# Writing the second bias of a gated edge layer into its PSUM bank by ScalarE instead of adding it by a matmul

## The diff under test

The bias `b2` is loaded into all 128 partitions in float32. At the start of the gated stage two matmuls of zeros write each of the two core banks once. In every step ScalarE copies `b2` into the step's core bank, once VectorE has read that bank's message of two steps before; both `W2` products then accumulate onto it, and the product with ones is gone. The parts of `b2`, their masks and their matrix of ones are gone from the setup.

```diff
-        k["b2s"] = sb("b2s", [P, D], BF16)
-        k["ones3"] = sb("ones3", [P, P], BF16)
+        k["b2"] = sb("b2", [P, D])
...
-                act.dma_start(b2r[:], a["b2"].to_broadcast((PARTS, D))).then_inc(loaded, 16)
+                act.dma_start(k["b2"][:], a["b2"].to_broadcast((P, D))).then_inc(loaded, 16)
...
-                split(link, nc, b2r[:], [b2p[:, i] for i in range(PARTS)], b2q[:])
-                pick(link, nc, k["b2s"][0:PARTS], [b2p[:, i] for i in range(PARTS)], k["sel"], PARTS)
...
             def _(pool):
+                nc.gpsimd.memset(nought[:], 0.0).then_inc(nought_made, 1)
...
             def _(pe):
+                pe.wait_ge(nought_made, 1)
+                for i in range(2):
+                    nc.tensor.matmul(core_ps[:, i], nought[:, 0:P], nought[:], start=True, stop=True).then_inc(opened, 1)
...
                 def core(s):
                     pe.wait_ge(relu_made, s + 1)
+                    pe.wait_ge(bias_laid, s + 1)
                     o = core_ps[:, s % 2, 0:D]
                     for c in range(2):
-                        nc.tensor.matmul(o, rt[:, s % 2, c * P:(c + 1) * P], k["w2"][:, c], start=(c == 0), stop=False)
-                    nc.tensor.matmul(o, k["ones3"][:], k["b2s"][:], start=False, stop=True).then_inc(core_made, 1)
+                        last = nc.tensor.matmul(o, rt[:, s % 2, c * P:(c + 1) * P], k["w2"][:, c], start=False, stop=(c == 1),
+                                                skip_group_check=True)
+                    last.then_inc(core_made, 1)
...
             def _(act):
+                def lay(s):
+                    if s < STEPS:
+                        if s >= 2:
+                            act.wait_ge(msg_made, s - 1)
+                        nc.scalar.copy(core_ps[:, s % 2, 0:D], k["b2"][:]).then_inc(bias_laid, 1)
+
+                act.wait_ge(opened, 2)
                 for s in range(STEPS + 1):
                     if s < STEPS:
                         act.wait_ge(z_made, s + 1)
                         nc.scalar.activation(gate[:, s % 4], z[:, s % 2, D:], ACT.Sigmoid).then_inc(gate_made, 1)
                     if s % 2:
+                        lay(s - 1)
                         for j in (s - 1, s):
                             act.wait_ge(turned, j + 1)
                             nc.scalar.activation(rt[:, j % 2], hid_ps[:, j % 2, 0:2 * P], ACT.Relu).then_inc(relu_made, 1)
+                        lay(s)
```

More of the change, by code:

```diff
@@ L329, in setup @@
         erest = tmp("erest", [P, ED * P])
-        b2r = tmp("b2r", [PARTS, D])
-        b2p = tmp("b2p", [PARTS, PARTS, D], BF16)
-        b2q = tmp("b2q", [PARTS, D])
         wef = {c: tmp(f"wef{c}", [EROWS, w[c]["width"]]) for c in w}
@@ L505, in _ @@
                     nc.vector.memset(w[c]["we"][:], 0.0)
-                nc.vector.memset(k["b2s"][:], 0.0)
-                nc.vector.memset(k["ones3"][:], 1.0)
                 nc.vector.memset(sa[:], 0.0)
@@ L557, in _ @@
                 take(range(0, 4))
-                for g, size in ((0, 1), (PARTS, PARTS * ED)):
+                for g, size in ((PARTS, PARTS * ED),):
                     for i in range(PARTS):
@@ L620, in gated_steps @@
         hot = sb("g_hot", [P, 4, P], F32, scope)
+        nought = sb("g_nought", [P, 512], BF16, scope)
         edge_ps = ps("edge_ps", [P, 2, 512], scope)
@@ L633, in gated_steps @@
         core_made = sem("g_core_made", scope)
+        nought_made = sem("g_nought_made", scope)
+        opened = sem("g_opened", scope)
+        bias_laid = sem("g_bias_laid", scope)
         msg_made = sem("g_msg_made", scope)
```

## The program it belongs to

```python
ei = jnp.concatenate([x[src], edge_attr], axis=-1)
core = jnp.maximum(ei @ W1 + b1, 0.0) @ W2 + b2
gate = jax.nn.sigmoid(ei @ Wg + bg)
msg = gate * core
agg = jax.ops.segment_sum(msg, dst, num_segments=x.shape[0])
out = layer_norm(agg + x) * gamma + beta
...                                  # an attention layer with two convolutions follows
```

## Baseline

| | |
|---|---|
| median of 3 runs | 3859.54 us |
| profiled execution, its own time | 3858.01 us |
| its span in the trace | 3856.2 us |
| PE busy in the span | 3389.4 us (88%) |
| PE weight loads | 2889.7 us (75%) |
| VectorE (DVE) busy | 3171.6 us (82%) |
| ScalarE (ACT) busy | 2110.8 us (55%) |
| GpSimd (POOL) busy | 2125.2 us (55%) |
| stretch 300 to 1300 us: PE, DVE, ACT, POOL busy | 903.20, 711.86, 320.38, 425.46 us |
| in that stretch: mean granted clock of TensorE, DMA share | 0.96, 0.44 |

### One profiled run, no edit

How to read it: one execution, slowest core, us unless ns; L and a number is a source line. 1 busy time by engine, 2 the same in 40 slices (tenths; PEclk the granted TensorE clock), 3 DMA queues, 4 the chain that set the end, 5 groups by cost and what they waited for, 6 DMA issues and landing times. The chain is left out here.

```text
span 3856.2 us, 94985 instructions
## 1 busy us (share of the span) xinstructions
PE 3389.4 (88%) x25656; PEld 2889.7 (75%) x25864; DVE 3171.6 (82%) x10839; ACT 2110.8 (55%) x8723; POOL 2125.2 (55%) x1946
## 2 busy tenths in 40 slices
PE   5799999999947799999999999996277999999990
PEld 2577777777723799999999999996256888889880
DVE  6577777777777698999899998987776999999987
ACT  0233333333313688888888887886334555666650
POOL 3344444444333787777777777773465444444443
PEclk8899999999979899999999999998698999999995
DMA  6644444444402787888888787874102333333331
GB/s 167 197 133 131 133 133 131 133 132 131 128 34 109 165 172 162 165 160 164 161 161 165 159 165 155 164 157 85 54 20 73 105 106 106 109 108 112 107 91 37
DMA packets 269903, 489.85 MB, mean 127 GB/s; under 512 B 73054, under 2 KB 119866, under 8 KB 269408
## 3 DMA queue, kind: packets, MB, share of 16 engines
q0 software_dynamic: 147008, 383.36, 43.2%
q1 hardware_dynamic: 114854, 90.80, 8.3%
q10 hardware_dynamic: 7546, 9.86, 0.8%
HBM read 451.82 MB, written 32.04 MB: 125 GB/s over the span
## 5 line engine op out<-in xcount | busy, mean ns | idle before, releaser
L1261 POOL DMA_INDIRECT t_xl<-d_xl,idx x832 | 802.7, 965 | 613.1 <-PE banks L1315 436.8
L1315 PE MATMUL banks<-t_xl,t_exps_t 128*128 128x128 f32 (+1 forms) x4160 | 760.0, 314 | 43.7 <-ACT t_exps_t L1348 39.5
L1285 PE MATMUL banks<-t_leaky,att_col 128*128 128x128 f32 x4992 | 720.7, 281 | 11.1 <-issue 0.2
L1342 ACT ACTIVATE t_exps<-banks,t_low 128x128 f32<-128x128 f32 x2080 | 724.9, 356 | 0.3
L1268 POOL DMA_INDIRECT t_xl<-d_xr,idx x416 | 644.1, 1548 | 129.1 <-issue 126.4
L657 POOL DMA_INDIRECT g_xw<-d_xw,idx x416 | 393.6, 946 | 570.3 <-DVE g_z L730 403.8
L1285 PEld LDWEIGHTS banks<-t_leaky,att_col 128*128 128x128 f32 x4992 | 661.8, 192 | 20.9
L1377 DVE SCALAR_TENSOR_TENSOR acc<-acc,t_fade,banks 128x128 f32 (+1 forms) x2080 | 663.1, 368 | 1.7 <-issue 0.7
L1315 PEld LDWEIGHTS banks<-t_xl,t_exps_t 128*128 128x128 f32 x4160 | 529.2, 191 | 114.1 <-ACT t_exps_t L1348 89.8
L1299 PE MATMUL banks<-ident,t_xl 128*128 128x128 f32 x2496 | 560.8, 278 | 34.8 <-DMA t_xl<-d_xr,idx 23.0
L1334 ACT ACTIVATE t_slope<-banks 128x512 f32<-128x512 f32 (+1 forms) x832 | 408.3, 491 | 243.6 <-PE banks L1305 220.8
(11 more groups left out here) (191 smaller groups left out, 5821.7 us busy)
## 6 DMA issues: line engine op xcount, KB each, us to landing
t_dlb<-d_dl SPq DMA_DIRECT2D x104, 256.0 KB
g_eat<-in_ea64t SPq DMA_DIRECT2D x416, 32.0 KB, 2.1
t_xl<-d_xl,idx POOLq DMA_INDIRECT x832, 4.3
t_ea<-d_ea SPq DMA_DIRECT2D x208, 36.0 KB
d_xw<-s_xws SPq DMA_DIRECT2D x26, 256.0 KB, 4.6
g_xw<-d_xw,idx POOLq DMA_INDIRECT x416
d_xl<-p_xls SPq DMA_DIRECT2D x26, 256.0 KB
d_xr<-p_xr SPq DMA_DIRECT2D x26, 256.0 KB, 2.2
```

The lines of the kernel that those rows point to most:

```text
L1261: nc.gpsimd.indirect_dma_start(out=xl[:, i.slot(RING)], out_offset=None, in_=k[f"d_xl{layer}"], in_offset=at).then_inc(xl_in[i.slot(RING)] ...
L1285: last = nc.tensor.matmul(o, w["att_col"][:, c:c + 1].to_broadcast((P, P)), leaky[:, j.slot(4), c * P:(c + 1) * P], start=False, stop=(c = ...
L1315: last = nc.tensor.matmul(sum_ps[:, j.slot(2), cols], exps_t[:, j.slot(2), h * P:(h + 1) * P], xl[:, j.slot(RING), cols], start=True, stop ...
L1342: last = nc.scalar.activation(exps[:, j.slot(2), cols], wide_ps[:, j.slot(2), cols], ACT.Exp, bias=low[:, j.slot(2), h:h + 1], accum_out=s ...
```

## Expected

The prediction took the gated stage as bound by TensorE's own stream; 3859.5 us less 46 us for the dropped products gave 3814 us, with nothing counted for the setup. The range was 3804 to 3836 us.

## On the chip

The edit saved 1.7% of the run time.

The changed kernel takes 3797.81 us, the median of 4 runs (3792.67 to 3797.99), against 3859.51 us before. The ratio over all runs is 0.9834, with a 95% interval of 0.9817 to 0.9851 (the two medians alone give 0.9840).

The account below looks back on a forecast made before the run.

Parts of the forecast that it names:

- the loop's 46 us: Gated loop: one bf16 product per step leaves TensorE's stream, 0.22 us a pair, 46 us over 208 pairs.
- The price of the product: TensorE's stream in the gated loop: the dropped product occupies 0.11 us, its distance to the next matmul, not its row's 0.27.
- ScalarE's two copies a pair: Gated loop: each copy takes about 0.42 us on ScalarE, and both should be hidden, also in a pair of 4.29 us.
- Writing zeros to the two banks: Zeroing the core banks costs under a microsecond, once.
- A second wait ahead of each core: Gated loop: first weight load exposed, 0.08 us added per step, 33 us, giving 3893 us; slower by over 0.2%: chance 0.06.
- The setup: VectorE's setup ahead of the gated loop: it mostly waits for TensorE there, so nothing was counted for its shortening.
- a few microseconds shorter: VectorE's setup: how much shorter the change was expected to make it, with no gain counted in the time.

## Afterwards

### Why the loop's 46 us were right and the time still came out lower

The main cause of the measured gain is TensorE's stream in the gated loop, from which one bf16 product a step is gone. The pair of steps fell from 4.51 to 4.29 us and the loop from 935.2 to 888.8 us, 46.4 us. Putting a bf16 product of zeros back at the same place in that stream, off the path of the core, made the loop 935.1 us again and the kernel 3842.55 us, 45 us slower than the changed one, although VectorE still got the core as early as in the changed kernel. Of the 62 us of the whole change, 46 are this loop, about 10 are the setup ahead of it, and 6 stay open.

Point by point:

- The price of the product was forecast at 0.11 us, its distance to the next matmul, and not the 0.27 us of its row; 416 steps gave 46 us. This held: 46.4 us. By the rows' 0.27 us the loop would have lost 112 us. The Trainium skill, Perfetto Trace Analysis, section Identifying the Most-Contended Engine, says that matmul busy time is a bad measure of how close a kernel is to roofline, since matmuls are pipelined; the trace agrees that it does not show the room left: from 300 to 1000 us TensorE is busy 700 of 700 us both before and after, while the pair became 5% shorter.
- ScalarE's two copies a pair were forecast to be hidden. This held: they take 0.37 and 0.39 us, end at 706.23 and 707.36 us, and the next core at 707.60 does not wait for them; over 350 to 1150 us the core's weight loads waited 0.5 us for ScalarE, as before.
- Writing zeros to the two banks was forecast at under a microsecond. This held: the trace has a matmul of zeros of 0.63 us at 119.03 us, and TensorE waits 15.2 us ahead of it and 3.3 us behind it, for the first edge features.
- A second wait ahead of each core could have kept its weight load from hiding. This did not happen: the distance from the core to the next product is 0.97 us, against 0.96.
- The setup was counted as nothing, "it mostly waits for TensorE there". This step failed. VectorE's waits for TensorE in the setup were taken for slack, but TensorE was waiting for VectorE at the time that mattered: while VectorE split the bias into bf16 parts, from 56.19 to 65.73 us, TensorE stood still for 10.49 us with both of its banks full. In the changed kernel, which has no splitting, the loop began at 123.0 instead of 133.0 us. The old kernel with the splitting alone cut took 3852.51 us against 3860.38; the changed kernel with the splitting and its masks put back took 3811.01 us against 3797.81. So it is worth 8 to 13 us by medians, and 8 to 10 us by the traces (from the reduction ahead of it to the first edge product).
- Its size was underrated too, "a few microseconds shorter": on the path it took 9.5 us. GpSimd was busy beside it; with GpSimd idle, at the end of the setup, the same work took 3.4 us.

The forecast, 3814 us, less the 10 us of the setup is 3804 us, the low end of its range. With the splitting put back, so that the loop was the main difference left, the kernel took 3811.01 us, 3 us below the forecast.

The remaining 6 us are not explained. In the two profiled executions 3.6 us of them lie in the stages behind the loop, whose code the change does not touch, and another 1.5 us come from the profiled execution of the kernel before, which was that much faster than its median. Chance is not the only candidate. Behind the loop three kernels with the old loop took 2788.0 to 2793.8 us, and three with the changed one 2781.5 to 2787.4 us, in one execution each. And the changed kernel with the product of zeros took 3842.55 us where the old one with the splitting cut took 3852.51 us, though loop and setup are equally long in these two. No run separates what else the change may have brought; its cause stays open.

### What to carry to other kernels

A matmul in a stream that never pauses costs its distance to the next one, and an engine with room that takes over its work saves that price once in each step. Work that a change drops far from its main place must be priced as well: look at what both neighbours wait for at that time, since two engines with a ring of two buffers wait for each other in turn, and a long piece on one of them between two exchanges delays what follows: here 9.5 us of work delayed the loop by 8 to 10 us. Behind the last exchange it cost nothing measurable: moved there, the splitting left the kernel as fast as without it.

### What the runs showed of the hardware

The splitting of the bias works on 3 of 128 partitions and took 9.5 us in its old place, 3.4 us at the end of the setup. GpSimd's timeline of the kernel before, beside the old place:

```profile
56.27 1.43 POOL L465 TENSOR_TENSOR s_erest<-s_ewin,s_eparts 128x512 f32<-128x512 f32 x1
57.77 0.69 POOL L466 CAST s_eparts<-s_erest 128x512 bf16<-128x512 f32 x1
58.53 1.15 POOL L467 TENSOR_TENSOR s_erest<-s_erest,s_eparts 128x512 f32<-128x512 f32 x1
```

And GpSimd in the kernel with the splitting moved to the end, at its first operation after that place:

```profile
120.02 0.98 POOL L657 DMA_INDIRECT g_xw<-d_xw,idx  x1 [47.98 <-POOLq L190]
```

GpSimd had been idle for 48 us there. A subtraction of two 3x256 tiles took 1.49 us beside GpSimd's work, 0.41 us alone; three multiplications by a mask took 3.11 and 0.89 us. In the old place VectorE's operations ended just behind the GpSimd operations that had started ahead of them: the first subtraction at 57.98 us behind 57.70, the cast after it at 58.59 behind 58.46, the second subtraction at 59.96 behind 59.68. In the changed kernel other operations stand beside GpSimd's series, and three of them are slow in turn, as VectorE's timeline shows:

```profile
61.62 1.49 DVE L565 CAST s_swf<-s_swin 128x512 f32<-128x512 int32 x1
63.14 0.71 DVE L566 TENSOR_SCALAR s_dcl<-s_dwf 128x512 f32<-128x512 f32 x1
63.89 2.82 DVE L568 TENSOR_SCALAR s_dlw<-s_dwf,s_toff 128x128 f32<-128x128 f32 x4
```

Before the change the same three took 0.43, 0.43 and 0.87 us, from 73.92 us on, when GpSimd's series, which ended at 70.7 us, was over. A cast just ahead of them, started at 61.16 us and so ahead of GpSimd's next subtraction at 61.29 us, took 0.42 us in both. The Trainium skill, SBUF — State Buffer, section Who interferes with whom, says that a VectorE instruction with two inputs in SBUF contends with a GpSimd instruction that reads SBUF, and that VectorE's two-port modes contend with GpSimd, the later one waiting. The subtraction's 1.49 against 0.41 us agrees with it; no run here took GpSimd's work away to separate it from other causes.
